# First graph convolution: both dense products as three fp16 passes over split inputs

## The edit

Both products read fp16 high and low halves in place of fp32: high x high, high x low and low x high, added up in the same bank. ScalarE rounds the scaled input to the high half (inputs times 16, weights times 1024) and VectorE subtracts to get the low half. In the first stage ScalarE rounds unit u+2 right after product u, ahead of copying product u out; VectorE's scaling of the input runs three units ahead. In the second stage the relu result stays in fp32 in `h1r`, ScalarE copies each pair of feature blocks to fp16, and VectorE subtracts. The factors are taken out again where ScalarE copies the first product out and where VectorE scales the rows; the batch norm's scale and bias carry the factor 16. The loops of the first stage and of ScalarE and VectorE in the second are now written out for all 14 units, in a new order in the second: ScalarE rounds the rows of unit u and then makes the hidden halves of u+2; VectorE scales the rows of u, makes the low hidden halves of u+2, then the low half and the copy of u-1.

```diff
--- before.py
+++ after.py
@@ -1930,10 +1930,20 @@
     moments = part.take([H1, 2])
     rstd, scale, bias = part.take([H1]), part.take([H1]), part.take([H1])
     h1r = part.take([2, H1, 512])
+    w2_16 = part.take([2, H1, D], F16)
+    at_hidden = part.at
+    h1_16 = part.take([2, 2, H1, 512], F16)
+    after_hidden, part.at = part.at, at_hidden
+    w1_16, agg16 = part.take([2, 2, H1 * P], F16), part.take([2, 2, 2, 512], F16)
+    part.at = after_hidden
     rows, rows16 = part.take([2, 4, D]), c.h16
     words = c.xnT.rearrange("p a b -> p (a b)")
     loaded, ready, kept = c.constants.sem, c.sem("conv1_h1_ready"), c.sem("conv1_h1_kept")
     by_dis = c.sem("conv1_unit_by_degrees")
+    w_high, w_low = c.sem("conv1_w1_high"), c.sem("conv1_w1_low")
+    agg_high, agg_low = c.sem("conv1_agg_high"), c.sem("conv1_agg_low")
+    UNITS = 2 * NS
+    PARTS = ((0, 0), (0, 1), (1, 0))
     def columns(s, h):
         t0, nt = HALVES[h]
@@ -1966,72 +1976,91 @@
         @block.tensor
         def _(pe):
-            pe.wait_ge(loaded, c.constants.at(32))
-            def step(s, first):
-                for h, (t0, nt) in enumerate(HALVES):
-                    pe.wait_ge(by_dis, s * 2 + h + 1)
-                    if not first:
-                        pe.wait_ge(kept, s * 2 - 1 + h)
-                    for m in range(H1):
-                        for k in range(2):
-                            last = pe.matmul(c.psum[:, 4 * h + m, 0:nt * P], w1T[:, k, m * P:(m + 1) * P],
-                                             c.agg[:, k, columns(s, h)], start=(k == 0), stop=(k == 1))
-                    last.then_inc(ready, 1)
-            step(0, True)
-            with pe.Fori(1, NS) as s:
-                step(s, False)
+            pe.wait_ge(w_low, 1)
+            for u in range(UNITS):
+                h, n = u % 2, HALVES[u % 2][1] * P
+                pe.wait_ge(agg_low, u + 1)
+                if u >= 2:
+                    pe.wait_ge(kept, u - 1)
+                for m in range(H1):
+                    at = 0
+                    for k in range(2):
+                        for wp, xp in PARTS:
+                            at += 1
+                            last = pe.matmul(c.psum[:, 4 * h + m, 0:n], w1_16[:, wp, k, m * P:(m + 1) * P],
+                                             agg16[:, h, xp, k, 0:n], start=(at == 1), stop=(at == 6))
+                last.then_inc(ready, 1)
         @block.scalar
         def _(a):
-            with a.Fori(0, NS) as s:
-                for h, (t0, nt) in enumerate(HALVES):
-                    a.wait_ge(ready, s * 2 + h + 1)
-                    for pair in range(2):
-                        last = a.activation(h1_kept(s, h, pair), c.psum[:, 4 * h + 2 * pair:4 * h + 2 * pair + 2, 0:nt * P],
-                                            ACT.Copy)
-                    last.then_inc(kept, 1)
+            def high_part(u):
+                n = HALVES[u % 2][1] * P
+                a.wait_ge(by_dis, u + 1)
+                if u >= 2:
+                    a.wait_ge(agg_low, u - 1)
+                a.activation(agg16[:, u % 2, 0, :, 0:n], c.agg[:, 0:2, columns(u // 2, u % 2)], ACT.Copy, scale=XS
+                             ).then_inc(agg_high, 1)
+            a.wait_ge(loaded, c.constants.at(32))
+            a.activation(w1_16[:, 0, :, :], w1T, ACT.Copy, scale=WS).then_inc(w_high, 1)
+            high_part(0)
+            high_part(1)
+            for u in range(UNITS):
+                s, h = u // 2, u % 2
+                a.wait_ge(ready, u + 1)
+                if u + 2 < UNITS:
+                    high_part(u + 2)
+                for pair in range(2):
+                    last = a.activation(h1_kept(s, h, pair), c.psum[:, 4 * h + 2 * pair:4 * h + 2 * pair + 2, 0:HALVES[h][1] * P],
+                                        ACT.Copy, scale=1.0 / (XS * WS))
+                last.then_inc(kept, 1)
         @block.vector
         def _(v):
-            def scale(s, h):
+            def scale(u):
+                s, h = u // 2, u % 2
                 acc = c.agg[:, 0:2, columns(s, h)]
                 v.tensor_tensor(acc, acc, c.agg[:, 2:3, columns(s, h)].broadcast_to([P, 2, HALVES[h][1] * P]), ALU.mult
                                 ).then_inc(by_dis, 1)
-            def turn(s, last_step):
-                for h, (t0, nt) in enumerate(HALVES):
-                    if not last_step:
-                        scale(s + 1, h)
-                    cols = nt * P
-                    if last_step and h == 1:
-                        cols = (nt - 1) * P + LAST
-                    v.wait_ge(kept, s * 2 + h + 1)
-                    for m in range(H1):
-                        v.bn_stats(stats[:, m, ds(s * 2 + h, 1), :].rearrange("p a b -> p (a b)"),
-                                   h1_kept(s, h, m // 2)[:, m % 2, 0:cols])
+            def low_part(u):
+                n = HALVES[u % 2][1] * P
+                v.wait_ge(agg_high, u + 1)
+                if u >= 2:
+                    v.wait_ge(ready, u - 1)
+                v.scalar_tensor_tensor(agg16[:, u % 2, 1, :, 0:n], c.agg[:, 0:2, columns(u // 2, u % 2)], XS,
+                                       agg16[:, u % 2, 0, :, 0:n], ALU.mult, ALU.subtract).then_inc(agg_low, 1)
             v.wait_ge(c.dis_loaded, 16)
-            for h in range(2):
-                scale(0, h)
-            with v.Fori(0, NS - 1) as s:
-                turn(s, False)
-            turn(NS - 1, True)
+            scale(0)
+            scale(1)
+            v.wait_ge(w_high, 1)
+            v.scalar_tensor_tensor(w1_16[:, 1, :, :], w1T, WS, w1_16[:, 0, :, :], ALU.mult, ALU.subtract).then_inc(w_low, 1)
+            low_part(0)
+            scale(2)
+            low_part(1)
+            for u in range(UNITS):
+                s, h = u // 2, u % 2
+                if u + 2 < UNITS:
+                    low_part(u + 2)
+                if u + 3 < UNITS:
+                    scale(u + 3)
+                cols = HALVES[h][1] * P
+                if u == UNITS - 1:
+                    cols = (HALVES[h][1] - 1) * P + LAST
+                v.wait_ge(kept, u + 1)
+                for m in range(H1):
+                    v.bn_stats(stats[:, m, u, :], h1_kept(s, h, m // 2)[:, m % 2, 0:cols])
     vec, root = c.sem("conv1_bn_vec"), c.sem("conv1_bn_root")
     relu, tiles = c.sem("conv1_relu_done"), c.sem("conv1_rows_ready")
+    w2_high, w2_low = c.sem("conv1_w2_high"), c.sem("conv1_w2_low")
+    h1_high, h1_low = c.sem("conv1_h1_high"), c.sem("conv1_h1_low")
     scaled, turned, copied = c.sem("conv1_rows_scaled"), c.sem("conv1_rows_turned"), c.sem("conv1_agg_copied")
     high, low = c.sem("conv1_rows_high"), c.sem("conv1_rows_low")
     stored = [c.sem(f"conv1_stored{h}") for h in range(2)]
-    def by_unit(engine, unit):
-        unit(0, 0, None, True)
-        unit(0, 1, (0, 0), True)
-        with engine.Fori(1, NS) as s:
-            unit(s, 0, (s - 1, 1), False)
-            unit(s, 1, (s, 0), False)
     with nc.Block() as block:
@@ -2045,11 +2074,13 @@
             v.wait_ge(root, 1)
             step.done(v.reciprocal(rstd, rstd))
             step.wait()
-            step.done(v.tensor_tensor(scale, rstd, c.columns("L0_gnn_g1"), ALU.mult))
+            step.done(v.scalar_tensor_tensor(scale, rstd, XS, c.columns("L0_gnn_g1"), ALU.mult, ALU.mult))
             step.wait()
             step.done(v.tensor_tensor(bias, moments[:, :, 0], scale, ALU.mult))
             step.wait()
-            step.done(v.tensor_tensor(bias, c.columns("L0_gnn_b1"), bias, ALU.subtract))
+            step.done(v.scalar_tensor_tensor(bias, c.columns("L0_gnn_b1"), XS, bias, ALU.mult, ALU.subtract))
+            v.wait_ge(w2_high, 1)
+            v.scalar_tensor_tensor(w2_16[:, 1, :, :], w2T, WS, w2_16[:, 0, :, :], ALU.mult, ALU.subtract).then_inc(w2_low, 1)
             def after(s, h):
                 nt = HALVES[h][1]
@@ -2060,6 +2091,17 @@
                 v.wait_ge(turned, s * 2 + h + 1)
                 v.tensor_copy(c.agg[:, 0:2, columns(s, h)], c.psum[:, 4 + 2 * h:6 + 2 * h, 0:nt * P]).then_inc(copied, 1)
+            def hidden_low(s, h, first):
+                n, u = HALVES[h][1] * P, s * 2 + h
+                if not first:
+                    v.wait_ge(tiles, u - 1)
+                for q in range(2):
+                    m = slice(2 * q, 2 * q + 2)
+                    v.wait_ge(h1_high, u * 2 + q + 1)
+                    v.tensor_tensor(h1_16[:, h, 1, m, 0:n], h1r[:, h, m, 0:n], h1_16[:, h, 0, m, 0:n], ALU.subtract
+                                    ).then_inc(h1_low, 1)
             def unit(s, h, former, first):
                 nt, u = HALVES[h][1], s * 2 + h
                 if not first:
@@ -2068,11 +2110,19 @@
                 v.wait_ge(tiles, u + 1)
                 for t in range(nt):
                     last = v.tensor_scalar(rows[:, h, t, :], c.psum[:, 2 * h + t // 2, (t % 2) * D:(t % 2 + 1) * D],
```

(45 more changed lines are left out.)

## The program it belongs to

```python
def _gcn_conv(x, W, row, col, n_nodes):
    xl = x @ W.T
    ...
    norm = dis[row] * dis[col]
    msg = xl[row] * norm[:, None]
    return jax.ops.segment_sum(msg, col, num_segments=n_nodes)
...
h = _gcn_conv(x, W1, row, col, n_nodes)
h = jax.nn.relu(_batchnorm(h, g1, b1))
h = _gcn_conv(h, W2, row, col, n_nodes)
```

## The kernel as it stood

| what | value |
|---|---|
| median of 3 executions | 3529.42 us (3525.08 to 3534.16) |
| profiled execution, its own time | 3519.44 us |
| its span | 3517.7 us |
| granted TensorE clock, mean of the span | 0.895 |
| busy over the span | PE 2883.1 us (82%), DVE 2190.7 (62%), ACT 1209.9 (34%) |
| first product, last batch statistics end | 909.7 us |
| second product's stage, first relu to last copy into `agg` | 913.0 to 1014.9 us |
| first row gathered in the next phase | 1026.5 us |

### Profiler output for the unedited kernel

How to read it: one execution, slowest core, us unless ns; L and a number is a source line. 1 busy time by engine, 2 the same in 40 slices (tenths; PEclk the granted TensorE clock), 3 DMA queues, 4 the chain that set the end, 5 groups by cost and what they waited for, 6 DMA issues and landing times. The chain is left out here.

```text
span 3517.7 us, 58073 instructions
## 1 busy us (share of the span) xinstructions
PE 2883.1 (82%) x19892; PEld 2085.3 (59%) x19892; DVE 2190.7 (62%) x5611; ACT 1209.9 (34%) x2366; POOL 1544.5 (44%) x1567
## 2 busy tenths in 40 slices
PE   2754889888979889768489987988989969997998
PEld 2652555554655555457478976766766646665544
DVE  6947666544443333376967547699888826886543
ACT  1330333332421111022133325555554403334554
POOL 1023777770027777611033337477777632331000
PEclk9766899999989999878699998899989988997999
DMA  5232455541035555545233338533333350111000
GB/s 159 100 100 93 144 164 167 170 159 61 30 129 167 168 166 172 158 163 164 75 115 95 92 109 264 163 106 106 106 104 100 92 192 22 42 42 38 21 27 25
DMA packets 211417, 401.92 MB, mean 114 GB/s; under 512 B 30373, under 2 KB 153051, under 8 KB 205549
## 3 DMA queue, kind: packets, MB, share of 16 engines
q0 software_dynamic: 67200, 183.13, 18.0%
q1 hardware_dynamic: 128500, 147.10, 12.4%
q10 hardware_dynamic: 15484, 68.62, 5.4%
HBM read 294.82 MB, written 103.92 MB: 113 GB/s over the span
## 5 line engine op out<-in xcount | busy, mean ns | idle before, releaser
L1252 POOL DMA_INDIRECT scr<-xn_table,src_i x448 | 427.2, 954 | 191.1 <-issue 167.8
L1252 POOL DMA_INDIRECT scr<-h_table,src_i x364 | 348.0, 956 | 237.0 <-issue 234.5
L1252 POOL DMA_INDIRECT xnT<-xn_table,src_i x364 | 359.8, 988 | 197.0 <-issue 180.0
L1089 PE MATMUL psum<-scr 128*128 128x128 f32 (+1 forms) x3248 | 337.1, 260 | 59.6 <-issue 56.6
L1089 PEld LDWEIGHTS psum<-scr 128*128 128x128 f32 (+1 forms) x3248 | 317.0, 156 | 96.7 <-issue 71.2
L849 ACT ACTIVATE scr<-scr,agg 128x128 f16<-128x128 f16 x574 | 209.0, 397 | 144.6 <-DVE scr L832 139.7
L1096 DVE SCALAR_TENSOR_TENSOR agg<-psum,agg 128x256 f32 (+1 forms) x182 | 88.8, 488 | 253.8 <-PE psum L1083 198.1
L2928 POOL DMA_INDIRECT scr<-xn_table,scr x112 | 118.9, 1062 | 258.8 <-PE psum L3004 175.8
L4129 PE MATMUL psum<-scr 128*128 128x512 f16 (+2 forms) x1197 | 209.0, 329 | 16.5 <-ACT scr L4067 9.8
L732 ACT ACTIVATE agg<-psum 128x392 f16<-128x392 f32 x240 | 118.7, 497 | 281.8 <-PE psum L754 281.5
L765 PE MATMUL psum<-scr,agg 128*128 128x512 f16 x735 | 198.1, 389 | 1.2 <-DVE agg L688 1.2
(11 more groups left out here) (512 smaller groups left out, 6396.7 us busy)
## 6 DMA issues: line engine op xcount, KB each, us to landing
adjacency_table<-agg ACTq DMA_DIRECT2D x15, 1568.0 KB
scr<-adjacency_table ACTq DMA_DIRECT2D x15, 1568.0 KB, 7.3
expert_results<-scr SPq DMA_DIRECT2D x56, 256.0 KB, 3.1
xnT<-xnT_table SPq DMA_DIRECT2D x2, 5376.0 KB, 22.3
agg<-in_L_ffn_W SPq DMA_DIRECT2D x16, 512.0 KB, 9.6
x_table<-scr SPq DMA_DIRECT2D x14, 512.0 KB, 3.6
xn_table<-scr SPq DMA_DIRECT2D x14, 512.0 KB, 5.4
scr<-x_table SPq DMA_DIRECT2D x14, 512.0 KB, 6.6
```

The costliest lines, as they stand in the source:

```text
L1089: last = pe.matmul(bank[b][:, s, :], lhs, hot_tile(hot_b, t), start=(t == 0 and n == 0), stop=(t == CT - 1 and n == pieces - 1))
L1252: g.indirect_dma_start(out=rows[:, u, t, :], out_offset=None, in_=table, in_offset=bass.IndirectOffsetOnAxis(ap=index(t), axis=0)).then_in ...
```

## Forecast, written ahead of the run

TensorE was taken to bound both stages before, and a ScalarE-VectorE ring the second stage after. First stage -17 us and second +47 us sum to +30, taken as +28: 3557 us, range 3540 to 3575.

## On the chip

The edit cost 0.74% of the run time.

The changed kernel takes 3547.91 us (median of 6, 3542.93 to 3556.89) against 3525.36 us of the kernel before in the same comparison (median of 6): ratio 1.0074, 95% interval 1.0054 to 1.0095, so 26 us slower. Its profiled execution has a span of 3541.2 us against 3517.7.

The account below looks back on a forecast made before the run.

Parts of the forecast that it names:

- the ring: Second stage: ScalarE and VectorE wait for each other by queue order, 21.3 us for two units, not TensorE's pace.
- First stage: First product: three fp16 passes shorten TensorE's work, splitting the first inputs costs 3 to 4 us; net about -17 us.
- the forecast of 3.0: First stage: time saved per two units, in us; seven times this is 21 us less.
- The 11.8: First stage before: us for two units, from their 32 of the first window's 65 records.
- the 8.8: First stage after: TensorE's us for two units, 24 passes for four tiles and 24 shorter ones for three.
- Second stage: Second product: TensorE falls to about 11 us per two units, the queues' waits set the pace; 149 us against 102.
- the 1.2 us for some ten handovers: Second stage: allowance for handovers between engines, added to the instruction lengths in the 21.3 us for two units.
- +47: Second stage: forecast loss in us, 149 us where the stage took 102.
- What lies ahead of the six turns: Second stage: time before the six turns of two units, put at 12 us beside their 128 us.
- +30: Both stages: sum of -17 and +47 us, taken as +28 since overlap inside each engine shaves a little.
- TensorE's clock: Second stage: half-idle TensorE may get a lower clock; at half clock its 11 us just reach 21, adding little.
- The way to the other side: Second stage: ScalarE and VectorE overlap, about 12 us each per two units, some 5 us gained, about 3510 us; faster 0.06.

## Review

### Why the prediction was right, and where its sum was off

The prediction was 3557 us with a range of 3540 to 3575, 28 us more than before, and slower at 0.87. Measured were 3547.91 us, 26 us slower than the kernel before by the ratio 1.0074 (interval 1.0054 to 1.0095, or 19 to 33 us).

**The main cause.** In the second stage the new order of two queues closes a ring between ScalarE and VectorE. ScalarE may not make the hidden halves of unit u+2 before it has rounded the rows of u, for which VectorE must have scaled them; VectorE scales u+1 only after it has subtracted the halves of u+2, which ScalarE must have made, and after two further instructions. A turn of two units takes 20.1 us where it took 13.6, and the stage 140.7 us where it took 101.8. Shown by two moves of a few lines, without any work taken out: with VectorE's two further instructions put into its waiting time the turn fell to 16.1 us and the kernel took 3522.05 us (ratio 1.0013 to the kernel before); with ScalarE's hidden halves ahead of its rounding the ring was open, the turn fell to 10.9 us and the kernel took 3494.97 us (ratio 0.9944, 0.9923 to 0.9965), faster than before the change.

**First stage, right.** The step was that three fp16 passes take TensorE from 11.8 to 8.8 us for two units, just above VectorE's 8.5, and that splitting the first inputs costs 3 to 4 us, for a net gain of 17 us. The traces give 17.4. ScalarE's first instruction after a four-tile product shows the rhythm of two units, before

```profile
865.10 1.02 ACT L1992 ACTIVATE xnT<-psum 128x1024 f32 x1 [5.36 <-PE psum L1979]
...
877.13 1.02 ACT L1992 ACTIVATE xnT<-psum 128x1024 f32 x1 [5.35 <-PE psum L1979]
```

and after:

```profile
857.33 1.06 ACT L2002 ACTIVATE scr<-agg 128x1024 f16<-128x1024 f32 x1 [2.94 <-PE psum L1991]
...
866.41 1.06 ACT L2002 ACTIVATE scr<-agg 128x1024 f16<-128x1024 f32 x1 [2.94 <-PE psum L1991]
```

That is 12.03 us before and 9.08 us after, a ratio of 0.755, and ScalarE still waits for the product; VectorE works 8.3 of the 9.08 us. The first matmul starts 8.5 us after the weights are asked for in place of 4.8. The gain of 2.95 us per two units met the forecast of 3.0 because both prices were 0.2 to 0.3 us too low. The 11.8 was a share of the records in a window; the 8.8 came from 0.235 us per pass, lowered by the span's mean clock of 0.895. But 12 of these passes took 2.76 us in the trace before at a granted clock of 1.00: there was no lower clock to take out, and the 0.235 was long because the last of the 12 is counted with its full 0.378 us. One starts every 0.216 us, which gives the 9.08. The page FP8 and Floating Point Precision of the Trainium skill, section TensorE Precision Notes, says that true fp32 takes four passes through the array; three against four is 0.75, and the trace agrees. With the first product alone changed the kernel took 3499.11 us, ratio 0.9958 (0.9941 to 0.9975).

**Second stage, right in mechanism, its size 8 us too large.** The ring was priced at 21.3 us per turn and came at 20.10. The term that was mis-sized is the 1.2 us for some ten handovers, on top of a sum that counted every instruction at its full length. The timeline after shows a handover of 0.03 to 0.09 us (the scaling ends at 948.51 and the rounding starts at 948.54; a copy ends at 952.10 and its subtraction starts at 952.19), and a follower on the same engine that starts 0.1 us before its forerunner has ended (1.06 us of rounding from 948.54, the relu at 949.50). The lengths of all links of a turn add up to 20.7 us, and the overlaps outweigh the handovers by 0.6 us, where the forecast added 1.2. That is 1.8 us too much, and a second term hid 0.6 of it: the three-tile unit was priced at three quarters of the four-tile one, 8.6 us, and its links measure 9.2 (its rounding takes 0.84 us against 1.06). Over six turns 1.2 us too much is 7.2 of the 8 us by which +47 missed +38.9. The first turn is another 1.7 us shorter, as it has no former unit. What lies ahead of the six turns was put at 12 us and took 14.9, what lies behind them at 9 and took 6.9.

**The total, in part by luck.** By the traces the stages moved by -17.4 and +38.9 us, together +21.5, where the forecast had +30 and took 28 of it. The measured +26 lies nearer to the forecast than the stages do. From the first gathered row of the next phase to the end, code that no kernel here changes, the six traces took 2488 to 2502 us (2491 before, 2494 after), so a few microseconds of any total belong to no stage. The same holds for the 20 us that the open ring gained over the kernel before, where its two stages gained 30.

**TensorE's clock, right as far as tested.** The step was that a lower clock there would add little. The granted clock was 0.83 in each of the last five turns, TensorE's busy time in one rose from 12.88 to 13.62 us, against 10.85 us at a clock of 1.00 with the ring open, and every one took 20.10 us. With the second product in a single pass the granted clock was 0.50, which is 1.2 GHz, over four whole turns, and the turn was again 20.10 us. The kernel took 3544.59 us, ratio 1.0084 against 1.0074. That three passes at half clock would just reach the ring was not shown: no run had them.

**The way to the other side.** It said that if ScalarE and VectorE overlapped after all, each would need about 12 us for two units, and the time would be about 3510 us. With the order of the change each works 10.9 to 11.1 us in a turn of 20.1 and waits for the other in most of the rest. With ScalarE's order turned they do overlap, at 10.9 us per turn, and the kernel is 46 us faster than the changed one. The rival's arithmetic was even too timid (it gave the second stage a gain of 5 us, the open ring gained 12.4); only its condition failed, and that condition is read in the order of the queues, not in any busy share. The page Perfetto Trace Analysis of the Trainium skill, section Tensor Engine Instruction (MATMUL, LD_WEIGHTS), says that ScalarE and VectorE take their instructions in strict order. The trace agrees: VectorE idled 3.69 us ahead of a subtraction while two instructions behind it had all that they needed, and they ran in that gap once they stood in front.

### What to carry to other kernels

Before adding up busy times, write the queues of the engines side by side and follow one unit through them: where A's next instruction waits for B and B's stands behind one that waits for A, the time of a turn is the sum of both engines' links, not the larger of their loads. Work that another engine waits for (here the hidden halves) goes ahead of work whose own input comes late (here the rounding), and work that nobody waits for goes into the gaps. A change that only wins on TensorE should be timed by stage, since here a gain of 17 us in one stage was hidden by a loss of 39 in the other.

### What the runs showed of the hardware

With three passes and an open ring, ScalarE, VectorE and TensorE were each busy for 42.9 to 43.4 of 43.45 us: the handovers that the ring shows (0.03 to 0.09 us) left no visible gap where the work was ready ahead of time. And TensorE's granted clock differed from run to run in the same stage: 1.00 where it was busy for 43.38 of 43.45 us, 0.84 where it worked for 82.75 of 120.60 us with gaps of up to 3.8 us, and 0.50 for 80.40 us in which it was busy for 40.84, the last with one pass in place of three. The page TensorE: Matmul & The Clock Gate of the Trainium skill, section What's actually happening, names two clocks, 1.2 and 2.4 GHz; the windows at 0.50 and at 1.00 agree, and 0.84 would be a mean of both over its 120.60 us. The lower clock cost nothing here because the matmuls were off the path.
